# One queue for the early transfers, and a new split of block 1's and block 2's tap sums, in a convolution, scan and recurrence kernel

### What is the reference?

```python
K = 16; N = 64
x_pad = jnp.pad(x, ((0, 0), (K - 1, 0), (0, 0)))
conv = conv_b + sum(x_pad[:, k:k + L, :] * conv_w[k, 0] for k in range(K))   # conv_w = cond_1024
proj = conv @ Wp + bp
B_t, C_t = softplus(proj[..., :N]), tanh(proj[..., N:])
u = x @ Ws + bs
decay = 1.0 - softplus(dt_log) * softplus(A_log)
state_t = decay * state_{t-1} + dt * B_t * u_t;  y_t = C_t * state_t
x = x + y @ Wo + bo
# second layer, h0 = cond_1024
h_t = tanh(h_{t-1} @ Wh + x_t @ Wx + b)
x = x + h
```

### What was edited?

The transfers that ScalarE issued (`params`, the second half of block 0's `early4`, `Wps`, `Wo`, `Wxh`) are issued by SyncE, put between the others. Of block 2's sums on TensorE, the half of k = 1 goes behind block 1's projection. `bp2` is computed ahead of block 1's taps, and the last two of the eight instructions of `tap_of_second` (tap 15 of both halves) come after `scan_out(0)`, which writes `y`.

```diff
@@ block.sync
+            sp.dma_start(params[:, :], vec).then_inc(params_in, 16)
             load_early(0, 0)
+            load_early(0, 1)
+            sp.dma_start(Wps_sb[:, :, :].rearrange("p k n -> p (k n)"), Wps).then_inc(Wps_in, 16)
             load_x(0)
             load_early(1, 0)
             load_early(1, 1)
+            for j in range(2):
+                sp.dma_start(Wo_sb[j * N:(j + 1) * N, j, :], Wo).then_inc(Wo_in, 16)
             load_third(0)
             load_third(1)
+            sp.dma_start(Wxh_sb[:, :, :, :].rearrange("p w k n -> p (w k n)"), Wxh).then_inc(Wxh_in, 16)
             load_x(1)
             load_slot(3, 0)
             load_slot(3, 1)
@@ block.scalar
-            act.dma_start(params[:, :], vec).then_inc(params_in, 16)
-            act.dma_start(early4[:, 1, 0:CHUNKS, :, :, :].rearrange("p h c j n -> p (h c j n)"),
-                          x4_first[0, :, 1]).then_inc(early_in[0][1], 16)
-            act.dma_start(Wps_sb[:, :, :].rearrange("p k n -> p (k n)"), Wps).then_inc(Wps_in, 16)
             act.wait_ge(shifts_ready, F)
             nc.scalar.activation(warm[:, :], shifts[:, :], ACT.Exp)
-            for j in range(2):
-                act.dma_start(Wo_sb[j * N:(j + 1) * N, j, :], Wo).then_inc(Wo_in, 16)
...
             evacuate(0)
-            act.dma_start(Wxh_sb[:, :, :, :].rearrange("p w k n -> p (w k n)"), Wxh).then_inc(Wxh_in, 16)
             evacuate(1)
@@ block.tensor
             conv_early(1, 0)
             conv_early(1, 1)
-            for k in range(2):
+            def conv_third(k):
+
                 pe.wait_ge(third_in[k], 16)
                 for g in range(2):
                     conv_group(rec_ps[1][k][:, 0:COLS].rearrange("p (j n) -> p j n", j=2), third4, k, g)
+
+            conv_third(0)
             pe.wait_ge(tail_step, SCANNED_IN)
...
             for k in range(2):
                 project(1, k)
+            conv_third(1)
             pe.wait_ge(Wxh_in, 16)
@@ block.vector
             for i in range(SET_UP):
                 set_up(i)
-            for i in range(len(vector_taps(1))):
+            dve.wait_ge(bp_ps_ready, 1)
+            nc.vector.tensor_tensor(bp2[:, :], x1_ps[:, 0:2], params[:, V_BP:V_BP + 2], ALU.add).then_inc(bp_ready, 1)
+            for i in range(6):
                 tap_of_second(i)
-                if i == 3:
-                    dve.wait_ge(bp_ps_ready, 1)
-                    nc.vector.tensor_tensor(bp2[:, :], x1_ps[:, 0:2], params[:, V_BP:V_BP + 2], ALU.add
-                                            ).then_inc(bp_ready, 1)
             for i in range(F):
                 factor(0, i)
             softplus(0)
             scan_in(0)
             scan(0)
             scan_out(0)
+            for i in range(6, len(vector_taps(1))):
+                tap_of_second(i)
             join_second(0)
             join_second(1)
             residual(0, 0)
```

### What does the profiler show before the change?

One profiled execution on the slowest core, in us unless ns is written; L12 is line 12 of the kernel. 1 busy time (PEld: TensorE's weight loads), 2 busy tenths in 40 slices (PEclk: granted clock), 3 DMA queues, 4 the chain that ended last, 5 costly groups with the idle time before them and its releaser, 6 DMA issues.

```text
span 223.0 us, 24893 instructions
## 1 busy us (share of the span) xinstructions
PE 200.5 (90%) x11360; PEld 170.2 (76%) x11360; DVE 163.8 (73%) x477; ACT 131.7 (59%) x684; POOL 36.6 (16%) x93
## 2 busy tenths in 40 slices
PE   6858759798999999999989999999999999999994
PEld 6726538687878879797879787878788797978793
DVE  2873864689899898989898989899898989342100
ACT  3341522566667676757575767666676767575442
POOL 2000020121211111121212121212111111211111
PEclk9999985999999999999999999999999999999999
DMA  5999530284726654574538372857263011000000
GB/s 198 380 397 357 144 118 23 73 253 147 243 88 203 222 172 127 164 243 138 193 96 307 97 256 72 244 156 247 83 207 123 25 55 40 24 24 25 24 24 24
DMA packets 16070, 33.65 MB, mean 151 GB/s; under 512 B 1584, under 2 KB 10032, under 8 KB 16048
## 3 DMA queue, kind: packets, MB, share of 16 engines
q1 hardware_dynamic: 15312, 31.99, 44.2%
q10 hardware_dynamic: 736, 1.42, 1.7%
HBM read 29.20 MB, written 4.19 MB: 150 GB/s over the span
## 4 chain that ended last, share of the span: by engine, by line
PE 82%; DMA 7%; issue 6%; SPq 2%; ACT 1%; POOL 0%; POOLq 0%
PE psum L429 38%; PE psum L420 14%; PE psum L379 13%; DMA slots<-in_x 7%; PE psum L409 7%; PE psum L389 7%; PE psum L399 3%; ACT h L330 1%; SPq L153 1%; SPq L167 1%; SPq L157 1%; SPq L163 0%; POOL out_sb L233 0%; POOLq L52 0%; POOLq L232 0%
## 5 line engine op out<-in xcount | busy, mean ns | idle before, releaser
L429 PEld LDWEIGHTS psum<-h,Wxh_sb 128*32 128x32 f32 x8192 | 116.2, 111 | 36.4 <-ACT h L330 33.0
L429 PE MATMUL psum<-h,Wxh_sb 128*32 128x16 f32 x8192 | 125.1, 186 | 10.4 <-ACT h L330 8.1
L330 ACT ACTIVATE h<-psum 128x16 f32<-128x16 f32 x512 | 87.8, 183 | 73.9 <-PE psum L429 64.4
L682 DVE SCALAR_TENSOR_TENSOR conv_acc<-x_sb,params,conv_acc 128x256 f32<-128x256 f32 x168 | 74.9, 494 | 0.0
L233 POOL TENSOR_TENSOR out_sb<-x,h 128x128 f32<-128x128 f32 x64 | 32.0, 520 | 96.6 <-ACT h L330 96.6
L420 PE MATMUL psum<-x,Wxh_sb 128*32 128x128 f32 x1056 | 45.7, 275 | 1.8 <-issue 1.8
L379 PE MATMUL psum<-slots,diag 128*32 128x256 f32 x512 | 41.0, 384 | 0.0
L650 DVE SCALAR_TENSOR_TENSOR x<-psum,params,x_sb 128x128 f32<-128x128 f32 x64 | 19.4, 346 | 19.6 <-PE psum L409 15.2
L420 PEld LDWEIGHTS psum<-x,Wxh_sb 128*32 128x32 f32 x1056 | 25.7, 110 | 2.6 <-issue 2.6
L389 PE MATMUL psum<-conv,Wps_sb 128*32 128x128 f32 x576 | 26.6, 282 | 0.0
L282 ACT ACTIVATE z_sq<-z_exp,shifts 128x128 f32<-128x128 f32 x64 | 24.8, 392 | 0.1
(11 more groups left out here) (52 smaller groups left out, 95.8 us busy)
## 6 DMA issues: line engine op xcount, KB each, us to landing
slots<-in_x SPq DMA_DIRECT2D x26, 640.0 KB, 4.5
x_sb<-in_xp SPq DMA_DIRECT2D x8, 512.0 KB, 7.1
out_dram<-out_sb SPq DMA_DIRECT2D x32, 128.0 KB, 1.7
x_now<-in_xb SPq DMA_DIRECT2D x14, 256.0 KB, 2.7
early<-in_x_first SPq DMA_DIRECT2D x3, 512.0 KB, 8.4
third<-in_x SPq DMA_DIRECT2D x2, 640.0 KB, 12.8
early<-in_x_first ACTq DMA_DIRECT2D x1, 512.0 KB, 5.1
Wxh_sb<-in_Wxh ACTq DMA_DIRECT2D x1, 512.0 KB, 8.6
```

What stands on the lines that cost most here:

```text
L330: nc.scalar.activation(h[:, m, s, :].rearrange("p (j b) -> p j b", j=2), src, ACT.Tanh).then_inc(h_ready[m], 1)
L429: last = nc.tensor.matmul(to[q * Q:(q + 1) * Q], Wh_sb[:, k, at:at + Q], before, start=False, stop=k == 1, skip_group_check=True)
L682: ins = nc.vector.scalar_tensor_tensor(out=(conv if last else conv_acc)[:, k, :, :], in0=x_sb[:, k, :, first:first + JCOLS], scalar=params ...
```

### How fast was the old version?

| what | value |
|---|---|
| times of 3 runs | 226.42 us median, 224.67 to 226.43 |
| profiled execution | 224.84 us, span 223.0 us |
| granted TensorE clock, mean | 0.984 |
| PE busy | 200.5 us (90%) |
| DVE busy | 163.8 us (73%) |
| ACT busy | 131.7 us (59%) |
| DMA packets | 33.65 MB, mean 151 GB/s |
| ScalarE's queue (q10) | 736 packets, 1.42 MB |
| SyncE's queue (q1) | 15312 packets, 31.99 MB |

### What happened to the run time?

The edit cost 0.52% of the run time.

| kernel | median | lowest to highest | runs |
|---|---|---|---|
| before | 225.41 us | 224.67 to 226.55 | 20 |
| after | 226.59 us | 225.71 to 227.92 | 20 |

The ratio is 1.0052, 95% interval 1.0034 to 1.007: the change makes the kernel 1.18 us slower. The profiled execution after has a span of 224.2 us, before 223.0. Executions more than 1.5% above the fastest of the same kernel are left out of all ratios.

A forecast was written before the change was run, and what follows sets the result against it. The loop's start was taken as bound by the second slots transfer, with TensorE's own work ending almost together. 226.4 - 0.4 for the loop's start, and 0.3 less for the level of times before, gave 225.7 us, range 223.0 to 228.2.

The forecast's parts named there:

- one queue moves the same bytes at the same rate: Ahead of the loop: 6.5 MB still precede the second slots landing, expected at 21.5 to 22.5 us; loop start moves likeliest -0.4 us.
- these 0.4 us: Start of the one queue: its first large transfer is issued some 0.4 us later.
- x_sb lands at 8 us, y comes 1.3 us sooner: Before the loop: x_sb lands at 8 us, not 9.2; bp ahead and two taps of about 0.44 us off y's path.
- TensorE stands at the loop near 19 us: Ahead of the loop: the second third sum, 1.07 us, no longer delays outputs and projection; TensorE is ready three us earlier.
- Block 0 keeps its pace: First block of the loop: keeps its stalls, 1.05 and 1.83 us among others, and its granted clock of 0.82.
- The clock falls in the idle stretch ahead of the loop: Slower case: TensorE idles about 3 us, some 5 us at half clock add 2.5 us, 228.5; slower by over 1% 0.19.
- The base: Time before, taken as 226.4 us, with 0.3 less because one of three times before was 224.67.

### Why was the prediction wrong?

The forecast was 225.7 us and no clear change, by a loop that starts 0.4 us sooner. Measured was 226.59 us for 225.41 before, 0.52% slower (0.34% to 0.70%).

**The main cause.** Putting all early transfers into one queue made the kernel slower. With the new order of work but the two old queues the kernel took 0.999 (0.9967 to 1.0012) of the time before; with the whole change except that the small parameter table (params), one of the two halves of block 0's tap data for TensorE (the early data) and the output weights Wo went back into the second queue it took 0.9973 (0.9943 to 1.0003). Both intervals lie below that of the change, 1.0034 to 1.007. The direct test, one queue with the old order of work, gave 1.0021 (0.9991 to 1.0051) and decides nothing.

How the queue costs the time is read from the traces. The loop of blocks starts when the second transfer of tap data for block 3 has landed. In one queue it landed at 23.22 us, before at 22.12, and the loop's first matmul moved from 22.46 to 23.56 us. In these two executions nothing after it gave that back: the first block took 20.07 us for 20.08. Two things limit this reading. The kernel with three transfers put back started its loop at 23.05 us and was still no slower than the kernel before. And the kernel that waits for the landing two steps later took 0.9968 (0.9942 to 0.9995) of the time before, but its edit acts in every block: 1.5 of the 2.0 us that its profiled execution gained on the kernel after came from 15 later blocks that were each 0.10 us shorter, and only 0.53 us were there when block 1 started.

**The step that failed: "one queue moves the same bytes at the same rate".** The prediction saw rightly that the loop waits for this landing, but put it at 21.5 to 22.5 us, because 402 GB/s moved from 17.5 to 20 us with the second queue empty. That row was right for its stretch (405 after) and was carried to stretches with another content. The bytes were the same: 7.4 MB had moved at the landing in both kernels (not 6.5, since what was issued behind the transfer moved beside it). The rate was not: its mean up to the landing was 320 GB/s for 335. From 2.5 to 5 us 234 GB/s moved for 310, and from 10 to 12.5 us 308 for 419; up to 20 us 0.36 MB were missing, 0.9 us of transfer. The term stood in the sum with -0.4 us and measured +1.10. Its bounds did not fit either: a landing at 21.5 to 22.5 us and the 0.34 us from landing to first matmul give a loop that starts 0.6 us sooner to 0.4 later, not 0.8 sooner to 0.2 later.

- The later dip, the smaller part (0.15 of the 0.36 MB, counted from 5 to 12.5 us), belongs to the two 64 KB transfers of Wo, over 64 partitions each, in the middle of the queue. In the four profiled kernels that have them there, 299 to 313 GB/s moved from 10 to 12.5 us; in the four that have them in the other queue, 416 to 419. These four paid a part of it from 7.5 to 10 us, with 371 to 379 GB/s for 401 to 416. With Wo alone put back in the second queue the landing came at 22.87 us, 0.35 sooner. Why the packets around them are slow no run shows. The Trainium skill, "DMA: Bandwidth & Descriptors", section "Issuing engines are not separate DMA queues", says that issuing on several engines saves only the time to initiate. Here the bytes that moved depended on the queue as well, 2.75 or 2.90 MB from 5 to 12.5 us with Wo in the middle of one queue or beside it, and the measurement decides.
- The early dip, the larger part (0.22 MB), goes with params ahead of the first large transfer, whose issue moved from 0.73 to 1.19 us, and with half of the early data behind it; the two were not moved apart. The four kernels with params and all of the early data in the one queue moved 211 to 246 GB/s from 2.5 to 5 us, the four with params and half of the early data in the other queue 268 to 310. The prediction named these 0.4 us, but did not let them carry the landing past 22.5 us.

With params, half of the early data and Wo back in the second queue the kernel took 0.9973 (0.9943 to 1.0003), and the landing came at 22.70 us. That leaves 0.58 us of the landing's shift open.

**"x_sb lands at 8 us, y comes 1.3 us sooner": wrong.** Here x_sb is the input, y the scan's output for block 0, bp the projection's bias and z_abs the first activation of the projection. The first matmuls that wait for x_sb started at 9.44 us (9.21 before), y at 15.12 (15.08). Of the data that this chain needs, one queue brought params (2.5 for 5.1 us) and the projection weights (8.0 for 8.5 us) sooner, but not x_sb. The chain to y ran through x_sb, the projection and the activations. z_abs was not held by bp: with bp done at 9.32 us z_abs still started at 11.03, released by the projection, 1.13 us behind the start of its matmuls (1.12 before). Nor were the two taps that were moved on that chain, since with them behind y VectorE was idle for 0.59 us until ScalarE's first square came.

**"TensorE stands at the loop near 19 us": wrong.** Moving the third sum did bring the outputs forward, from 18.71 to 16.85 us. But then TensorE stood still for 1.75 us before the last four matmuls ahead of the loop and was through at 22.66 us. The same gap, 1.52 to 2.20 us, stands there in all six profiled kernels with the new order. The prediction took a stretch of work to be free to move as a whole. A load of 16 KB of instructions runs from 19.9 to 21.0 us in this trace (19.1 to 20.2 before), and in all eight profiled kernels these four matmuls start 2.3 to 2.6 us after that load begins. The first two stalls of block 0 end as long after such a load (before, loads at 23.53 and 27.53 us, ends at 25.88 and 30.05). So the code is a likely cause; no run took it away. The Trainium skill, "Runtime: NRT & Kernel Launch", section "Instruction fetch mechanics", has code refilled in blocks of 16 KiB; the page of the profile agrees, with 8 packets of 0.13 MB in all on a queue of kind instruction:

```profile
q8 instruction: 8, 0.13, 0.2%
```

The load itself, in the view of transfers from 19.8 to 19.9 us of the kernel after:

```profile
q8 instruction: 1, 0.02, 69.3%
```

So even with the data of before (landed at 22.1 us) the new order started the loop at 22.74. What it could have gained, at most the 0.36 us that TensorE had waited for data before, went into that gap.

**"Block 0 keeps its pace": right in the sum, and partly by luck.** Its duration was equal within 0.01 us, but not its parts. The granted clock over 22.5 to 42 us was 0.91 after and 0.82 before, which should have shortened it, and the stalls behind 32 us were longer (0.58, 0.85 and 1.37 us for 1.15 and 0.89). In the other six profiled executions block 0 took 19.9 to 22.2 us.

**"The clock falls in the idle stretch ahead of the loop": did not happen in the profiled execution of this kernel, and did in others.** TensorE was busy for 0.75 us of the 2.5 from 20 to 22.5, and the granted clock there and in block 0's first steps stayed at 1.00. But with the new order of work and the two old queues it was 0.50 from 23.1 to 26.5 us, and with Wo alone put back 0.58. Block 0 took 21.33 and 21.06 us in those two executions. What this costs on average the times do not separate; the first of these kernels was no slower than the one before.

**The base.** The forecast started from 226.42, the median of three runs; twenty gave 225.41. Beside that 1.0 us error the level that was forecast looked closer (225.7 for 226.59) than its change (-0.7 for +1.18).

### What carries over to other kernels?

Where a loop starts on a landing, sum what the queues move stretch by stretch, and do not carry one stretch's rate over to another with other transfers in it. In this kernel two small transfers over 64 partitions cost less beside the stream of large ones, in another queue, than in its middle (2.90 for 2.75 MB from 5 to 12.5 us), and small parameters ahead of the first large transfer went with a slower start.

An edit inside a loop acts in every pass. Moving one wait by two steps took this kernel from 1.0052 to 0.9968 of the time before, and most of that was 0.10 us in each of the 15 later blocks, where the data had long landed. Such a wait is worth moving to where its data is read, but its gain then says little of the first pass.

### What did the runs show of the hardware that was not expected?

TensorE does not always run at one pace in the first 10 us. The 16 matmuls of the first early tap sums over 256 columns took 383 to 391 ns each in four of the eight profiled executions, and 632 to 634 ns in the other four, kernels of both kinds among them. The view of groups by shape, 5 to 10.5 us, of the kernel after and of the one with the queue alone:

```profile
L369 PE MATMUL psum<-early,diag 128*32 128x256 f32 x16 | 1.3, 391 | 1.4 <-DMA early<-in_x_first 1.3
```

```profile
L369 PE MATMUL psum<-early,diag 128*32 128x256 f32 x16 | 2.2, 634 | 2.0 <-DMA early<-in_x_first 2.0
```

The clock column shows 1.00 for both there, but the record of the granted clock in the traces begins only at 4.2 to 5.0 us in the four fast ones and at 9.4 to 10.5 us in the others, so the 1.00 before that is no reading. What slowed the matmuls is not shown. It may be part of why runs of one kernel spread over 3 us (224.64 to 227.74 for the kernel before, 35 runs), which is more than this change moves; that was not tested.

A stretch of packets can be slow with the engines fully busy: from 10 to 12.5 us the DMA share was 1.06 at 308 GB/s, and 1.05 at 419. A share of 1 says nothing of the bytes moved.
